# Attention scores from two fp32r halves in 50-row stacks: mask on VectorE, V kept in SBUF, maxima pass head by head

### What does this kernel compute?

```python
B, S, D = 4, 1024, 256; H, Dh = 16, 16
h = layernorm(x) * (1 + ca) + sa
q, k, v = (heads(h @ w.T) for w in (wq, wk, wv))          # [B, H, S, Dh], float32
scores = einsum('bhqd,bhkd->bhqk', q, k) / sqrt(Dh)
scores = where(tril, scores, -inf)
out = einsum('bhqk,bhkd->bhqd', softmax(scores), v)
x = x + ga * (out.transpose(0, 2, 1, 3).reshape(B, S, D) @ wo.T)
x = x + gb * moe(layernorm(x) * (1 + cb) + sb)             # rms norm, router, top 2 of 8 experts
```

### What does the change do?

- q and k are cut into two float32 values of the fp32r type (high on ScalarE, the rest on VectorE); the middle part and GpSimd's subtraction are gone. Three products (48 rows) and the two rows of the maximum make a stack of 50 rows. Even heads lie in partitions 0 to 49 and odd heads in 64 to 113, so that two heads share one stack.
- The mask matmul of the maxima pass is gone. For blocks on the diagonal VectorE adds a 128 x 512 float32 mask and reduces in one instruction, with a bf16 tile as its elementwise output.
- V stays in SBUF after the projection. GpSimd copies a group's part from there into the tile that the third product reads, and the store and the load of V through DRAM are gone.
- The rows of ones that go with the maximum are written by 16 small DMAs instead of by GpSimd's memset.
- The maxima pass goes through the heads in order, as before: all 12 blocks of head 0, then of head 1.

```diff
-PRODUCTS = 6
-ROWS = PRODUCTS * DH + 2
+PRODUCTS = 3
+DATA = PRODUCTS * DH
+ROWS = DATA + 2
+PAIRS = HPG // 2
+HALF = P // 2
...
+def turn_of(m):
+    return m // MAXIMA, m % MAXIMA
+def beside(head):
+    return head % 2 * PAIRS + head // 2
...
# project
-        parts = [pool.sb(f"parts{n}", [P, 3, BLK], BF16) for n in range(4)]
+        parts = [pool.sb(f"parts{n}", [P, 2, BLK], F32R) for n in range(4)]
...
-                    for n in range(NB):
-                        sp.wait_ge(s["v_ready"], 4 * (j - 1) + n + 1)
-                        sp.dma_start(dram["v"][bass.ds(pb, 1), :, :, pu * NB + n, :].rearrange("a g p c -> p (a g) c"),
-                                     va[n][:].rearrange("p (g h) c -> p g (h c)", g=G)).then_inc(v_stored[n], 16)
...
-                            pe.wait_ge(s["rest_ready"], 4 * (j - 1) + n - 1)
+                            pe.wait_ge(s["low_ready"], 4 * (j - 1) + n - 1)
...
-                    nc.scalar.activation(mid[n], rest[n][:], ACT.Copy).then_inc(s["mid_ready"], 1)
...
-                        nc.scalar.activation(va[n][:, :, 0:DH], ps[:, V + n, 0:D].rearrange("p (h d) -> p h d", h=H),
-                                             ACT.Copy).then_inc(s["v_ready"], 1)
+                        nc.scalar.activation(keep["v"][:, bass.ds(pb, 1), pu * NB + n, :].rearrange("p a c -> p (a c)"),
+                                             ps[:, V + n, 0:D], ACT.Copy).then_inc(s["v_ready"], 1)
...
-                        nc.gpsimd.tensor_tensor(low[n], rest[n][:], mid[n], ALU.subtract).then_inc(s["low_ready"], 1)
...
-                    nc.vector.scalar_tensor_tensor(rest[n][:], ps[:, QK + n % 2, :], scale(n), high[n], ALU.mult,
-                                                   ALU.subtract).then_inc(s["rest_ready"], 1)
+                    nc.vector.scalar_tensor_tensor(low[n], ps[:, QK + n % 2, :], scale(n), high[n].bitcast(F32), ALU.mult,
+                                                   ALU.subtract).then_inc(s["low_ready"], 1)
...
# attend
-        qs = [pool.sb(f"qs{u}", [P, HPG, S], BF16) for u in range(NG)]
+        qs = [pool.sb(f"qs{u}", [P, PAIRS, S], F32R) for u in range(NG)]
...
+        masked = [pool.sb(f"masked{v}", [P, BLK], BF16) for v in range(3)]
...
-                for stack, name, order in ((qs, "q", (0, 1, 2, 0, 1, 0)), (ks, "k", (0, 0, 0, 1, 1, 2))):
+                for stack, name, order in ((qs, "q", (0, 1, 0)), (ks, "k", (0, 0, 1))):
                     for at, part in enumerate(order):
-                        sp.dma_start(stack[g][at * DH:(at + 1) * DH], dram[name][bass.ds(b, 1), part, heads].rearrange(
-                            "a h d s -> (a d) h s")).then_inc(loaded[g], 16)
-                sp.dma_start(vs[g][:], dram["v"][bass.ds(b, 1), g].rearrange("a p k c -> (a p) k c")).then_inc(m_loaded[g], 16)
+                        for parity in range(2):
+                            r = HALF * parity + at * DH
+                            sp.dma_start(stack[g][r:r + DH].bitcast(F32), dram[name][bass.ds(b, 1), part, g * HPG + parity:(g + 1) * HPG:2].rearrange(
+                                "a h d s -> (a d) h s")).then_inc(loaded[g], 16)
...
-                head, (qt, k0, n) = m // NM, MAXUNITS[m % NM]
+                head, unit = turn_of(m)
+                qt, k0, n = MAXUNITS[unit]
                 if used is not None:
                     pe.wait_ge(s_used[v], used)
-                on_diagonal = k0 + n == (qt + 1) * P
-                ins = nc.tensor.matmul(ps[:, MX + v, 0:n], qs[g][0:PRODUCTS * DH, head, qt * P:(qt + 1) * P],
-                                       ks[g][0:PRODUCTS * DH, head, k0:k0 + n], start=True, stop=not on_diagonal)
-                if on_diagonal:
-                    ins = nc.tensor.matmul(ps[:, MX + v, n - P:n], keep["identb"][:], keep["mask"][:], start=False, stop=True)
-                ins.then_inc(s_done[v], 1)
+                hold(pe, held)
+                data, pair = slice(HALF * (head % 2), HALF * (head % 2) + DATA), head // 2
+                nc.tensor.matmul(ps[:, MX + v, 0:n], qs[g][data, pair, qt * P:(qt + 1) * P],
+                                 ks[g][data, pair, k0:k0 + n], start=True, stop=True).then_inc(s_done[v], 1)
...
-                    ins = nc.tensor.matmul(ps[:, bank, at:at + width], ks[g][0:ROWS, head, kt * P:(kt + 1) * P],
-                                           qs[g][0:ROWS, head, q0:q0 + width], start=True, stop=True)
+                    rows, pair = slice(HALF * (head % 2), HALF * (head % 2) + ROWS), head // 2
+                    ins = nc.tensor.matmul(ps[:, bank, at:at + width], ks[g][rows, pair, kt * P:(kt + 1) * P],
+                                           qs[g][rows, pair, q0:q0 + width], start=True, stop=True)
...
+                    if s == DIAG[0] and (g == 0 or not isinstance(b, int)):
+                        pl.wait_ge(pv_done[1], FREE + NU // 2 * i)
+                        take_v((g - 1) % G, b if g == 0 else b + 1)
+            def take_v(g, b):
+                hold(pl, held)
+                nc.gpsimd.tensor_copy(vs[g][:, :, :, 0:DH], keep["v"][:, bass.ds(b, 1), :, g * HPG * DH:(g + 1) * HPG * DH].rearrange(
+                    "p a k (h d) -> p (a k) h d", h=HPG)).then_inc(vs_ready, 1)
...
-                nc.vector.tensor_reduce(out, ps[:, MX + v, 0:n], AX.X, ALU.max, negate=True).then_inc(s_used[v], 1)
+                if k0 + n == (qt + 1) * P:
+                    hold(dve, held)
+                    nc.vector.tensor_tensor_reduce(masked[v][:, 0:n], ps[:, MX + v, 0:n], keep["mask"][:, BLK - n:], -1.0, -MASKED,
+                                                   ALU.add, ALU.min, out).then_inc(s_used[v], 1)
+                else:
+                    nc.vector.tensor_reduce(out, ps[:, MX + v, 0:n], AX.X, ALU.max, negate=True).then_inc(s_used[v], 1)
...
# program
-        dram["q"] = scratch("q_parts", (B, 3, H, DH, S), BF16)
-        dram["v"] = scratch("v_tiles", (B, G, P, KT, P))
+        dram["q"] = scratch("q_parts", (B, 2, H, DH, S))
```

More of the change, by code:

```diff
@@ L72, in diagonal @@
     return unit[1][0][0] >= unit[0] * NB
+def turn_of(m):
+    return m // MAXIMA, m % MAXIMA
+def beside(head):
+    return head % 2 * PAIRS + head // 2
 MAXUNITS = [(qt, k0, min(BLK, (qt + 1) * P - k0)) for qt in range(KT) for k0 in range(0, (qt + 1) * P, BLK)]
+MAXIMA = len(MAXUNITS)
 class Ticks:
@@ L128, in modulation @@
         loads = [(wmod, dram["wmod"]), (keep["wq"], dram["wq"]), (keep["wk"], dram["wk"]), (keep["wv"], dram["wv"])]
-        FILLS = 13
+        FILLS = 11
         @block.sync
@@ L150, in _ @@
             nc.gpsimd.memset(keep["ones"][:], 1.0).then_inc(filled, 1)
[L151 to L156, removed]
+            pl.wait_ge(filled, 5)
+            nc.gpsimd.affine_select(out=keep["ident"][:], in_=keep["ident"][:], pattern=[[-1, P]], compare_op=ALU.not_equal,
+                                    fill=1.0, base=0, channel_multiplier=1).then_inc(filled, 1)
+            nc.gpsimd.affine_select(out=keep["mask"][:, BLK - P:], in_=keep["mask"][:, BLK - P:], pattern=[[-1, P]], compare_op=ALU.is_ge,
                                     fill=MASKED, base=0, channel_multiplier=1).then_inc(filled, 1)
@@ L225, in project @@
         PARTS = [("q", 0), ("q", 1), ("k", 0), ("k", 1)]
-        parts = [pool.sb(f"parts{n}", [P, 3, BLK], BF16) for n in range(4)]
-        high, mid, low = ([parts[n][:, part] for n in range(4)] for part in range(3))
-        rest = [pool.sb(f"rest{n}", [P, BLK], F32) for n in range(4)]
-        va = [pool.sb(f"va{n}", [P, H, 2 * DH], F32) for n in range(NB)]
+        parts = [pool.sb(f"parts{n}", [P, 2, BLK], F32R) for n in range(4)]
+        high, low = ([parts[n][:, part] for n in range(4)] for part in range(2))
         shift = pool.sb("shift", [P, 2, KC], F32)
@@ L237, in project @@
         names = ("stats_ready", "mv_ready", "var_ready", "std_ready", "rstd_ready", "xhat_ready", "xt_done", "shift_ready", "ht_ready",
[L238 removed]
+                 "qk_done", "high_ready", "low_ready", "v_done", "v_ready", "held",
                  "rows_done", "rows_copied", "gate_step", "rows_ready", "rows_stored")
         s = {n: pool.sem(n) for n in names}
[L241 removed]
+        x_loaded, qk_stored = pool.sems("x_loaded"), pool.sems("qk_stored", 4)
         block = ctx.enter_context(nc.Block())
@@ L263, in step @@
                         dst = dram[qk][bass.ds(pb, 1), :, half * H // 2:(half + 1) * H // 2, :, pu * BLK:(pu + 1) * BLK]
-                        sp.dma_start(dst.rearrange("a t h d s -> (a h d) t s"), parts[n][:]).then_inc(qk_stored[n], 16)
-                    for n in range(NB):
-                        sp.wait_ge(s["v_ready"], 4 * (j - 1) + n + 1)
-                        sp.dma_start(dram["v"][bass.ds(pb, 1), :, :, pu * NB + n, :].rearrange("a g p c -> p (a g) c"),
-                                     va[n][:].rearrange("p (g h) c -> p g (h c)", g=G)).then_inc(v_stored[n], 16)
```

(87 more changed lines are left out.)

7 lines of the change are left out of this document (1 added, 6 removed).

### What does the profiler show before the change?

How to read it: one execution, slowest core, us unless ns; L and a number is a source line. 1 busy time by engine, 2 the same in 40 slices (tenths; PEclk the granted TensorE clock), 3 DMA queues, 4 the chain that set the end, 5 groups by cost and what they waited for, 6 DMA issues and landing times. The chain is left out here.

```text
span 1238.2 us, 23450 instructions
## 1 busy us (share of the span) xinstructions
PE 1051.5 (85%) x6538; PEld 643.7 (52%) x6539; DVE 799.8 (65%) x1955; ACT 540.9 (44%) x866; POOL 458.4 (37%) x569
## 2 busy tenths in 40 slices
PE   4998469998999899999993677830899999999995
PEld 2555124343344334444421455630688888888885
DVE  3664468886788778888821588778655555555553
ACT  1565006665566666666681122224433333333331
POOL 1344402221122112222222178773255555555554
PEclk8999559999999999999996777555899999999998
DMA  4687980444444444444003657642244444444443
GB/s 153 218 274 248 150 131 7 80 83 80 75 78 81 80 77 78 82 80 79 11 15 112 208 206 250 235 152 79 39 80 81 80 81 81 80 81 81 77 83 54
DMA packets 103393, 133.09 MB, mean 107 GB/s; under 512 B 13993, under 2 KB 77614, under 8 KB 102162
## 3 DMA queue, kind: packets, MB, share of 16 engines
q1 hardware_dynamic: 86610, 105.01, 35.7%
q0 software_dynamic: 16704, 27.08, 12.0%
HBM read 82.79 MB, written 48.99 MB: 106 GB/s over the span
## 5 line engine op out<-in xcount | busy, mean ns | idle before, releaser
L687 ACT ACTIVATE att_prob<-att_ps 128x384 f32<-128x384 f32 (+2 forms) x384 | 298.7, 812 | 217.9 <-PE att_ps L645 217.7
L745 DVE TENSOR_REDUCE att_negmax<-att_ps 128x1 f32<-128x512 f32 (+3 forms) x512 | 293.2, 587 | 113.8 <-PE att_ps L595 68.3
L595 PE MATMUL att_ps<-att_ks,att_qs 96*128 96x512 bf16 (+3 forms) x768 | 257.8, 348 | 47.7 <-DMA att_ks<-k_parts 21.8
L726 POOL TENSOR_SCALAR_AFFINE_SELECT att_prob<-att_prob 128x256 f32<-128x256 f32 x256 | 103.9, 406 | 412.6 <-ACT att_prob L687 412.3
L645 PE MATMUL att_ps<-att_qs,att_ks 98*128 98x512 bf16 (+3 forms) x768 | 244.5, 330 | 1.8 <-ACT att_prob L687 1.3
L595 PEld LDWEIGHTS att_ps<-att_ks,att_qs 96*128 96x128 bf16 x768 | 76.3, 99 | 226.3 <-issue 117.2
L621 PE MATMUL att_ps<-att_prob,att_vs 128*32 128x512 f32 (+3 forms) x1536 | 165.2, 503 | 1.8 <-POOL att_prob L726 1.7
L1374 POOL DMA_INDIRECT exp_gb<-batch_gates,exp_batch x71 | 69.6, 980 | 171.3 <-DVE exp_y L1391 98.8
L1365 POOL DMA_INDIRECT out<-exp_y,exp_token x71 | 112.9, 1590 | 28.3 <-issue 21.1
L745 DVE TENSOR_REDUCE att_negmax_far<-att_ps 128x1 f32<-128x128 f32 (+3 forms) x256 | 122.8, 480 | 0.1
L1285 PE MATMUL exp_ps<-wuh,exp_xth 128*128 x284 | 119.7, 422 | 1.1 <-DVE exp_xtl L1396 1.1
(11 more groups left out here) (168 smaller groups left out, 1562.8 us busy)
## 6 DMA issues: line engine op xcount, KB each, us to landing
att_qs<-q_parts SPq DMA_DIRECT2D x96, 128.0 KB, 4.6
att_ks<-k_parts SPq DMA_DIRECT2D x96, 128.0 KB, 7.5
exp_x<-x_by_expert SPq DMA_DIRECT2D x71, 129.0 KB, 2.1
v_tiles<-prj_va SPq DMA_DIRECT2D x32, 256.0 KB, 3.5
att_vs<-v_tiles SPq DMA_DIRECT2D x16, 512.0 KB, 9.4
wu<-in_wu SPq DMA_DIRECT2D x8, 1024.0 KB, 7.0
q_parts<-prj_parts SPq DMA_DIRECT2D x16, 384.0 KB, 2.6
k_parts<-prj_parts SPq DMA_DIRECT2D x16, 384.0 KB, 2.7
```

What stands on the lines that cost most here:

```text
L595: ins = nc.tensor.matmul(ps[:, MX + v, 0:n], qs[g][0:PRODUCTS * DH, head, qt * P:(qt + 1) * P], ks[g][0:PRODUCTS * DH, head, k0:k0 + n], s ...
L687: nc.scalar.activation(prob[s % 2][:, head, 0:n], ps[:, ST + 2 * (c % 2):ST + 2 * (c % 2) + 2, :].rearrange("p a n -> p (a n)")[:, 0:n], A ...
L726: nc.gpsimd.affine_select(out=both, in_=both, pattern=[[0, 2], [1, P]], compare_op=ALU.is_ge, fill=0.0, base=0, channel_multiplier=-1).the ...
L745: nc.vector.tensor_reduce(out, ps[:, MX + v, 0:n], AX.X, ALU.max, negate=True).then_inc(s_used[v], 1)
```

### How long did it take before?

| | us |
|---|---|
| median of 3 runs | 1241.45 (1238.67 to 1243.43) |
| the profiled execution, its own time | 1240.81 |
| its span in the profile | 1238.2 |
| busy: TensorE (PE) | 1051.5 |
| busy: VectorE (DVE) | 799.8 |
| busy: ScalarE (ACT) | 540.9 |
| busy: GpSimd (POOL) | 458.4 |

### Faster or slower?

Run time went up by 19.4%.

| | before | after |
|---|---|---|
| median, us | 1241.22 (4 runs) | 1482.39 (4 runs, 1480.5 to 1483.89) |
| span of the profiled execution | 1238.2 | 1480.3 |
| TensorE busy | 1051.5 | 1312.3 |
| VectorE busy | 799.8 | 815.8 |
| mean granted clock of TensorE | 0.897 | 0.679 |

The changed kernel is slower: ratio 1.194, 95% interval 1.192 to 1.197. The forecast was 1200 us, in a range of 1160 to 1245.

The account below looks back on a forecast made before the run. No engine was taken as full: DVE and PE wait for each other, with DVE's 25 us a group as floor. Savings of 28 us in groups, 10 at the start and 3 in the projection sum to 41: 1200 us, range 1160 to 1245.

Parts of the forecast that it names:

- a group of four heads at 29 us: Attention: a group falls from 31 to 29 us as PE's side shortens; 14 groups with maxima save about 28 us.
- Halving the parts costs little by itself.: Score matmuls: 512-column fp32r ones start 0.23 us apart, nearly the 0.22 us of bf16, so fewer parts cost little.
- Side by side in different halves: Score matmuls: stacks in different array halves overlap where the maxima's and the step's heads differ in parity, about half the time.
- The clock as a risk: Attention: less PE work lowers the 0.99 clock; DVE binds at 32 us a group or more, about 1255 us; slower 0.14 overall.
- 0.2 us more as a risk: Diagonal blocks of the maxima: the masked reduce costs DVE 0.2 us more on each of 512 blocks, giving about 1255 us.
- 2 us a group, from 31 to 29: Attention: PE's shorter side, with about 1.9 us of mask matmuls gone, brings a group from 31 to 29 us.
- Its 31 us: Steady attention before the change: 20 takings of the output in 310 us, two a group, put a group at 31 us.
- VectorE alone sets the floor: Steady attention: DVE's share of a 31 us group, about 25 us, is the floor of a group and stays.
- The start of attention: Start: loads without V and with longer rows end earlier, saving about 10 us; the projection's shorter tail saves 3 us.

### Why was the prediction wrong?

**The main cause.** The prediction held the clock of TensorE at its value before, 0.99, and worked out a group of four heads at 29 us. In the changed kernel the granted clock is 0.50 through attention up to its last group, one of TensorE's two levels (1.2 GHz; full is 2.4), and a group takes 45.4 us where it took 29.8. Attention is 242 us longer, and that is the whole of the loss. The clock is withheld once the score matmuls contract over stacks of 48 and 50 rows where they had 96 and 98:

| kernel | rows of the two score passes | side by side | clock, 400 to 590 us | us |
|---|---|---|---|---|
| before | 96 and 98, bf16 | no | 0.99 | 1240.5 |
| changed | 48 and 50, fp32r | in part | 0.50 | 1482.4 |
| changed, all heads read the lower half | 48 and 50, fp32r | no | 0.50 | 1592.1 |
| changed, both halves in one contraction | 112 and 116, fp32r | no | 0.98 | 1282.3 |
| before with three products for six | 48 and 50, bf16 | no | 0.50 | 1680.3 |

The third and fourth rows have the same columns, type and masked reduce, and nothing side by side: more rows give the clock back and 310 us with it. The last row is the old kernel with low stacks and nothing else of the change but lighter loads: it loses the clock. With the mask alone moved to VectorE the old kernel kept 0.98. So neither fp32r, nor the overlap, nor the mask took the clock. Nor did the order of the heads: with the two heads of a pair taken in turn the clock was 0.50 but for 14 us, and in those 14 us the work of 20.7 us at half clock was done in 13.6. At that rate a group would take an estimated 31 us with 50-row stacks, near the 29.4 us that one takes inside a batch in the old kernel.

The Trainium skill, "TensorE: Matmul & The Clock Gate", Part 1, says that a monitor sets the clock by how busy TensorE has been recently. The trace disagrees if busy is read as PE's busy row: the changed kernel shows PE busy for 186.77 of 190 us and gets 0.50, while the old one shows 183.66 us and gets 0.99. Kernels that differ in the height of their stacks get different clocks at the same busy share, so the busy row doesn't tell which clock a kernel will get.

**"Halving the parts costs little by itself."** This is the step that failed: the prediction priced the lower stacks at nothing and kept the clock at 0.99 for them. It compared the pitch of 512-column matmuls (the distance from one start to the next), 0.23 us for fp32r and 0.22 us for bf16, both taken from stretches at full clock and from stacks of 96 to 128 rows. At full clock and full height it nearly holds. Nothing in the rows covered 50-row matmuls, and the pitch at the granted 1.2 GHz is about double: 0.40 us in the old kernel with low stacks, 0.43 us in the changed kernel with all heads in the lower half. The old kernel with low stacks, where columns and type are unchanged, goes from 1240.5 to 1680.3 us. Not all of that is the clock: its 128-row mask matmul stands between 48-row and 50-row ones, and each change of height adds 0.10 to 0.15 us to the pitch, an estimated 6 to 10 us of 60.3 us a group.

**Side by side in different halves: right, and not enough.** The prediction expected matmuls on stacks in different halves of the array to run side by side. The timeline of the changed kernel (start, duration, instruction) shows pairs that start together:

```profile
433.70 0.79 PE L582 MATMUL att_ps<-att_ks,att_qs 48*128 48x512 f32 x1
433.70 0.28 PEld L632 LDWEIGHTS att_ps<-att_qs,att_ks 50*128 50x128 f32 x1
433.70 0.79 PE L632 MATMUL att_ps<-att_qs,att_ks 50*128 50x512 f32 x1
```

Over 300 to 600 us 112 of 608 score matmuls start within 0.02 us of the one before. With the overlap taken away the kernel took 1592.1 us, so it saves 110 us at half clock. The Trainium skill, "TensorE: Matmul & The Clock Gate", "Part 3: Packing small matmuls — row/col tiling", names this as the remedy for a small contraction; the trace agrees that such matmuls run side by side. But before the change one 96-row matmul made a block of scores in one go at twice the clock, so packing only won back part of what lower stacks cost. Taking the two heads of a pair in turn, so that every step has both halves to do, took 1470.7 us.

**The clock as a risk.** The prediction did name a falling clock as a risk, but with a wrong cause (less work on PE), and lumped it with a slower reduce: DVE would then bind, at 1255 us. With the clock at 0.50, DVE doesn't bind in the steady part (it is busy 104.83 of 190 us); PE, in flight for 186.77 of 190 us, does. The term is 242 us, not the 14 us that 1255 us stands for. The low stacks were a reason in the diff to ask whether the clock holds, and the trace of the old kernel had a warning. In its first maxima pass PE was busy for 8.40 of 10 us and the clock was still 0.50:

```profile
160.00:170.00 10.00, 8.40 (x31) 2.60 (x30) 9.11 (x21) 0.00 (x0) 0.00 (x0) 0.50 1.06 170
180.00:190.00 10.00, 8.68 (x50) 4.27 (x51) 6.79 (x15) 4.79 (x7) 2.44 (x6) 0.74 0.00 1
190.00:200.00 10.00, 10.00 (x77) 4.09 (x75) 8.33 (x18) 7.57 (x10) 0.81 (x2) 1.00 0.07 16
```

**The mask moved to VectorE.** The prediction took a two-input instruction at the price of the reduce and named 0.2 us more as a risk. The instruction is 688 ns against 686 to 690, plus an 83 ns read of the accumulator. With this part alone in the old kernel the clock stayed at 0.98 and the time fell to 1230.6 us (ratio 0.993): a gain of about 10 us, 1.1 us for a group inside a batch (28.3 us for 29.4). The prediction hoped for 2 us a group, from 31 to 29. Its 31 us holds for the stretch it was read from, which has changes of batch in it; the average over attention is 29.8. That VectorE alone sets the floor was too strong; PE's shorter path counted for more than 2.7 us a group of reads (32 of 83 ns).

**The start of attention.** The prediction counted on 13 us here, from V kept on the chip, longer rows and a shorter tail of the projection. The DMA share is 0.15 in 170 to 180 us where it was 1.01, so the queues are empty some 10 us sooner, and the first score matmul starts at 135.73 us, not 140.53. Yet the first output is taken out at 195.1 us instead of 196.2: of 13 us 1 is left. The clock stays at 0.50 there, where before it was 0.74 in 180 to 190 us and 1.00 in 190 to 200 us. The order of the maxima counts too: with the two heads of a pair in turn, at the same 0.50, the first output comes at 187.7 us. How the 12 us divide was not taken apart. Rows twice as long didn't load faster: the loads of q and k ran at 131 to 143 GB/s after and, between those of V, at 130 to 139 GB/s before.

**What stays open.** The changed kernel with both halves in one contraction, at 0.98, is still 42 us slower than the old one, of which 32 us lie in attention's steady part (493.1 us between first and last output against 461.4) and 9 us before it. It has slower weight loads (192 ns at fp32r, 98 ns at bf16; behind a 128-column matmul of the maxima the next one often started 0.16 us later, where it was 0.07), the masked reduce and 14 loads of q and k a group for 12; which of these costs what was not taken apart. Two more things changed together with the rows filled: a low matmul takes up one half of the array only (two in different halves start together), and TensorE goes back and forth between 50-row and 128-row matmuls (at the weighing of V in every low kernel, at the mask too in the old kernel with low stacks). The runs don't tell which of the three decides about the clock. With both heads of a pair in turn, 146 of 606 score matmuls start together with the one before, so that 96 or 100 rows are at work for a part of the time, and the clock was 0.50 all the same but for 717 to 731 us. In those 14 us low matmuls found the clock high and lost it again; what raised it is open. In the last group, with no maxima left to make, it also came back for a part in the changed kernel:

```profile
860.00:880.00 20.00, 18.77 (x108) 6.08 (x107) 1.46 (x6) 11.96 (x19) 6.12 (x16) 0.70 0.04 9
```

With all heads in the lower half it stayed at 0.50 there too. So stacks of 50 rows do not rule out the full clock; they kept it away for nearly all of attention.

### What carries over to other kernels?

Before a stack of products is made lower to save work, ask whether TensorE keeps its clock: read the PEclk row, not the busy row, since a PE that shows 98% busy can be at half speed. When fewer rows cost the clock, packing has to make up for about a factor of two; here it won back 110 us of the 310 that lie between 50-row stacks without overlap (1592.1 us) and stacks of 112 and 116 rows (1282.3 us). In the forecast, price "the clock falls" by itself, with the pitches of the stage at 1.2 GHz (0.40 to 0.43 us for 512 columns here), add what a change of height between matmuls costs (0.10 to 0.15 us here), and don't take a pitch from matmuls of another height.

### What did the runs show of the hardware?

- With score matmuls of 48 and 50 rows the granted clock stayed at 0.50 for some 590 to 950 us on end, in bf16 and in fp32r, serial or partly side by side; with 96 and 98 rows (bf16) it was 0.99 over 400 to 590 us, with 112 and 116 (fp32r) 0.98.
- Of the same work with 48-row and 50-row stacks, 13.6 us at full clock did what takes 20.7 us at half clock.
- A change between 48-row or 50-row and 128-row matmuls added 0.10 to 0.15 us to the pitch at half clock; between 96-row or 98-row and 128-row ones in bf16 none showed (0.11 us after 256 columns, 0.06 us after 128).
- A reduce with a second operand and an elementwise output costs VectorE what a plain reduce does (688 and 690 ns for 512 columns), plus 83 ns for the read of the accumulator.
- Loading 128 columns of weights took 192 ns in fp32r and 98 ns in bf16 at full clock; where 512-column matmuls followed each other without a wait, the pitch was 0.23 us and 0.22 us.
